# Expert layer of a two-layer transformer tower: first product with the units on partitions, its weights fetched per tile

**Profile.** How to read it: one execution, slowest core, us unless ns; L and a number is a source line. 1 busy time by engine, 2 the same in 40 slices (tenths; PEclk the granted TensorE clock), 3 DMA queues, 4 the chain that set the end, 5 groups by cost and what they waited for, 6 DMA issues and landing times. The chain is left out here.

```text
span 1375.4 us, 23247 instructions
## 1 busy us (share of the span) xinstructions
PE 1051.7 (76%) x7542; PEld 696.5 (51%) x7543; DVE 726.0 (53%) x1984; ACT 612.1 (45%) x1153; POOL 218.5 (16%) x321
## 2 busy tenths in 40 slices
PE   0005658888705499999999708699999998699998
PEld 0004523333505276676677507467777776445554
DVE  2357557777364422222222158488888886634432
ACT  2444316666401023323333235399999997322221
POOL 5002005333320122222222101030000000100000
PEclk9999959999955699999999959799999999899999
DMA  9962955300591101100111047742121000100000
GB/s 352 427 275 94 275 134 145 88 25 2 180 315 57 46 31 33 35 31 31 38 31 31 23 149 229 198 137 62 34 67 28 2 2 22 34 0 16 15 15 16
DMA packets 71419, 128.20 MB, mean 93 GB/s; under 512 B 18460, under 2 KB 58980, under 8 KB 68004
## 3 DMA queue, kind: packets, MB, share of 16 engines
q1 hardware_dynamic: 66820, 114.76, 26.0%
q0 software_dynamic: 4512, 12.33, 2.8%
HBM read 92.40 MB, written 34.47 MB: 92 GB/s over the span
## 5 line engine op out<-in xcount | busy, mean ns | idle before, releaser
L1041 ACT ACTIVATE attn_core_prob<-attn_core_neg,attn_core_row_min 128x512 f32<-128x512 f32 x256 | 176.7, 721 | 27.8 <-DVE attn_core_row_min L1085 25.9
L1085 DVE CUSTOM_DVE_ANT_0 attn_core_neg<-attn_core_ps_s,neg_rel 128x512 f32<-128x512 f32 x256 | 168.7, 685 | 32.3 <-PE attn_core_ps_s L985 32.2
L994 PE MATMUL attn_core_ps_t<-ident,attn_core_prob 128*128 128x128 f32 x1024 | 162.6, 282 | 12.1 <-ACT attn_core_prob L1041 12.0
L994 PEld LDWEIGHTS attn_core_ps_t<-ident,attn_core_prob 128*128 128x128 f32 x1024 | 118.3, 142 | 58.6 <-ACT attn_core_prob L1041 44.7
L1674 ACT ACTIVATE experts_h_t<-experts_ps_t,b1c 128x128 f32<-128x128 f32 x312 | 84.9, 383 | 136.1 <-PE experts_ps_t L1625 136.1
L1613 PE MATMUL experts_ps_h<-w_all,experts_x_t 128*128 x312 | 142.6, 600 | 1.2 <-ACT experts_x_t L1665 0.6
L1632 PE MATMUL experts_ps_y<-w_all,experts_h_t 128*128 x624 | 141.2, 379 | 2.1 <-ACT experts_h_t L1674 2.1
L879 DVE CUSTOM_DVE_ANT_0 attn_core_junk<-attn_core_ps_s,neg_causal 128x384 bf16<-128x384 f32 (+3 forms) x256 | 113.7, 486 | 43.0 <-PE attn_core_ps_s L754 41.8
L1632 PEld LDWEIGHTS experts_ps_y<-w_all,experts_h_t 128*128 128x128 f32 x624 | 115.6, 190 | 16.9 <-issue 2.8
L1699 DVE COPY experts_h<-experts_ps_h 128x512 f32<-128x512 f32 x78 | 54.0, 692 | 129.9 <-PE experts_ps_h L1613 129.9
L835 ACT ACTIVATE attn_core_prob_t<-attn_core_ps_t 128x1024 f32<-128x1024 f32 (+1 forms) x96 | 83.9, 878 | 68.5 <-PE attn_core_ps_t L778 67.3
(11 more groups left out here) (240 smaller groups left out, 1691.7 us busy)
## 6 DMA issues: line engine op xcount, KB each, us to landing
embed_ring<-in_L_tok_weight SPq DMA_DIRECT2D x16, 2000.0 KB, 14.9
w_all<-in_L_ffn_w SPq DMA_DIRECT2D x16, 1024.0 KB, 13.1
qk_scratch<-attn_qk_parts SPq DMA_DIRECT2D x32, 384.0 KB, 4.6
attn_q<-qk_scratch SPq DMA_DIRECT2D x6, 1536.0 KB, 10.3
attn_k<-qk_scratch SPq DMA_DIRECT2D x6, 1536.0 KB, 15.8
qk_scratch<-attn_qk_parts SPq DMA_DIRECT2D x32, 256.0 KB, 4.5
qk_scratch<-attn_qk_parts SPq DMA_DIRECT2D x32, 128.0 KB, 5.3
combine_y<-y_rows SPq DMA_DIRECT2D x4, 1024.0 KB, 10.0
```

Of the source, the lines that this page charges most:

```text
L994: last = nc.tensor.transpose(ps_t[slot][:, kt * P:(kt + 1) * P], prob[:, slot, kt * P:(kt + 1) * P], ident[:])
L1041: nc.scalar.activation(prob[:, slot, 0:width[i]], neg[:, slot, 0:width[i]], ACT.Exp, bias=row_min[:, slot:slot + 1], scale=-1.0).then_inc( ...
L1085: nc.vector.tensor_tensor_reduce(neg[:, slot, 0:width[i]], ps_s[n % 2][:, 0:width[i]], neg_bias[:, lo:lo + width[i]], 1.0, BIG, ALU.add, A ...
```

**Old kernel.**

| what | value |
|---|---|
| median of 3 runs | 1375.7 us (1375.25 to 1380.56) |
| the profiled execution | 1377.16 us, its span 1375.4 us |
| PE busy, share of the span | 1051.7 us, 76% |
| PEld busy | 696.5 us, 51% |
| DVE busy | 726.0 us, 53% |
| ACT busy | 612.1 us, 45% |
| DMA | 128.20 MB, mean 93 GB/s |
| mean granted TensorE clock | 0.922 |

**Reference program.**

```python
D, H, O, E, TOPK = (256, 1024, 256, 8, 2)
logits = x_flat @ gate_w.T + gate_b
probs = jax.nn.softmax(logits * ROUTE_SCALE, axis=-1)
topk_vals, topk_idx = jax.lax.top_k(probs, TOPK)
dense_gate = jnp.zeros((N, E), probs.dtype).at[jnp.arange(N)[:, None], topk_idx].set(topk_vals)
h = jax.nn.relu(jnp.einsum('nd,edh->neh', x_flat, w1) + b1)
y = jnp.einsum('neh,eho->neo', h, w2) + b2
out_flat = jnp.einsum('ne,neo->no', dense_gate, y)
```

**Patch.** The first product is made with the weights as the stationary operand, so that the hidden units come out on the partitions: 16 products of 128 rows in place of 4 of 512 units, and neither the 8 transposes nor VectorE's copies. Only the second weights (8 MB) are loaded ahead; SyncE fetches the 1 MB of first weights of each tile's expert by a DMA per tile, into two slots. The move of the turned input out of PSUM goes from ScalarE to VectorE, and the PSUM buffers for input, hidden units and output are doubled.

```diff
@@ -1530,7 +1530,7 @@
                 chain(v.tensor_copy(scatter_row[:], nt["target"][:]))
 
 
-def experts_stage(nc, name, ident, wts, b1c, b2, tile_expert, gather_row, scatter_row, x_rows, y_rows, weights_in,
+def experts_stage(nc, name, ident, w1, w2, b1c, b2, tile_expert, gather_row, scatter_row, x_rows, y_rows, weights_in,
                   weights_all):
 
 
@@ -1539,26 +1539,26 @@
 
     st = Stage(nc, name)
     n_tiles = tile_expert.shape[1]
-    HALF = 512
+    PER_BANK = HC // 2
     with st:
         x_in = st.sb("x_in", [P, 2, D], F32)
         x_t = st.sb("x_t", [P, 2, DC, P], F32)
-        h = st.sb("h", [P, 2, HIDDEN], F32)
         h_t = st.sb("h_t", [P, 2, HC, P], F32)
+        w1_of = st.sb("w1_of", [P, 2, DC, HIDDEN], F32)
         y = st.sb("y", [P, 2, D], F32)
         b2r = st.sb("b2r", [P, EXPERTS, D], F32)
-        ps_x = st.ps("x", [P, DC, P])
-        ps_h = [st.ps(f"h{i}", [P, HALF]) for i in range(2)]
-        ps_t = [st.ps(f"t{i}", [P, HC // 2, P]) for i in range(2)]
-        ps_y = st.ps("y", [P, D])
+        ps_x = [st.ps(f"x{s}", [P, DC, P]) for s in range(2)]
+        ps_h = [[st.ps(f"h{s}{i}", [P, PER_BANK, P]) for i in range(2)] for s in range(2)]
+        ps_y = [st.ps(f"y{s}", [P, D]) for s in range(2)]
         loaded = st.sem("loaded")
         x_loaded = [st.zero_sem(f"x_loaded{s}") for s in range(2)]
         x_ps, x_ready = st.sem("x_ps"), st.sem("x_ready")
         h_ps, h_ready = st.sem("h_ps"), st.sem("h_ready")
-        t_ps, t_ready = st.sem("t_ps"), st.sem("t_ready")
         y_ps, y_ready = st.sem("y_ps"), st.sem("y_ready")
         y_stored = [st.zero_sem(f"y_stored{s}") for s in range(2)]
-        w1, w2 = wts
+        w1_in = [st.zero_sem(f"w1_in{s}") for s in range(2)]
+        FIRST, LAST = 3, (n_tiles - 2) // 2 * 2 + 1
+        TURNS = (LAST - FIRST) // 2
 
         st.begin()
         with nc.Block() as block:
@@ -1566,6 +1566,21 @@
             def _(sp):
                 sp.dma_start(b2r[:], bass.AP(tensor=b2.tensor, offset=b2.offset, ap=[[0, P], [D, EXPERTS], [1, D]])
                              ).then_inc(loaded, 16)
+
+                def first_weights(t, s, free=True):
+                    e = sp.value_load(tile_expert[0:1, bass.ds(t, 1)], min_val=0, max_val=EXPERTS - 1)
+                    if not free:
+                        sp.wait_ge(h_ps, count(2 * t - 2))
+                    sp.dma_start(w1_of[:, s], w1[bass.ds(e, 1)].rearrange("a (c p) n -> p (a c) n", p=P)
+                                 ).then_inc(w1_in[s], 16)
+
+                for t in range(FIRST):
+                    first_weights(t, t % 2, t < 2)
+                with sp.Fori(1, TURNS + 1) as u:
+                    for s in range(2):
+                        first_weights(2 * u + s + 1, 1 - s, False)
+                for t in range(LAST, n_tiles):
+                    first_weights(t, t % 2, False)
 
             @block.gpsimd
             def _(pool):
@@ -1598,130 +1613,115 @@
                 def expert(t):
                     return pe.value_load(tile_expert[0:1, bass.ds(t, 1)], min_val=0, max_val=EXPERTS - 1)
 
-                def turn_x(t, s, u):
+                def turn_x(t, s, u, first=False):
                     pe.wait_ge(x_loaded[s], 16 * u + 16)
-                    pe.wait_ge(x_ready, count(t))
+                    if not first:
+                        pe.wait_ge(x_ready, count(t - 1))
                     for c in range(DC):
-                        last = nc.tensor.transpose(ps_x[:, c, :], x_in[:, s, c * P:(c + 1) * P], ident[:])
+                        last = nc.tensor.transpose(ps_x[s][:, c, :], x_in[:, s, c * P:(c + 1) * P], ident[:])
                     last.then_inc(x_ps, 1)
 
-                def hidden(t, s, e):
+                def hidden(t, s, u, first=False):
+                    pe.wait_ge(w1_in[s], 16 * u + 16)
                     pe.wait_ge(x_ready, count(t + 1))
-                    pe.wait_ge(h_ready, count(2 * t))
+                    if not first:
+                        pe.wait_ge(h_ready, count(t - 1))
                     for half in range(2):
-                        for c in range(DC):
-                            last = nc.tensor.matmul(
-                                ps_h[half][:], x_t[:, s, c, :],
-                                w1[:, bass.ds(e, 1), c, half * HALF:(half + 1) * HALF].rearrange("p a n -> p (a n)"),
-                                start=c == 0, stop=c == DC - 1)
+                        for m in range(PER_BANK):
+                            at = (half * PER_BANK + m) * P
+                            for c in range(DC):
+                                last = nc.tensor.matmul(
+                                    ps_h[s][half][:, m, :],
+                                    w1_of[:, s, c, at:at + P],
+                                    x_t[:, s, c, :], start=c == 0, stop=c == DC - 1)
                         last.then_inc(h_ps, 1)
 
-                def turn_h(t, s):
-                    pe.wait_ge(t_ready, count(t))
-                    for half in range(2):
-                        pe.wait_ge(h_ready, count(2 * t + half + 1))
-                        for m in range(HC // 2):
-                            at = (half * HC // 2 + m) * P
-                            last = nc.tensor.transpose(ps_t[half][:, m, :], h[:, s, at:at + P], ident[:])
-                        last.then_inc(t_ps, 1)
-
-                def output(t, s, e):
-                    pe.wait_ge(t_ready, count(t + 1))
-                    pe.wait_ge(y_ready, count(t))
+                def output(t, s, e, first=False):
+                    pe.wait_ge(h_ready, count(t + 1))
+                    if not first:
+                        pe.wait_ge(y_ready, count(t - 1))
                     for m in range(HC):
-                        last = nc.tensor.matmul(ps_y[:], h_t[:, s, m, :],
+                        last = nc.tensor.matmul(ps_y[s][:], h_t[:, s, m, :],
                                                 w2[:, bass.ds(e, 1), m, :].rearrange("p a n -> p (a n)"),
                                                 start=m == 0, stop=m == HC - 1)
                     last.then_inc(y_ps, 1)
 
                 pe.wait_ge(weights_in, weights_all)
-                turn_x(0, 0, 0)
-                hidden(0, 0, expert(0))
-                turn_x(1, 1, 0)
-                turn_h(0, 0)
-
-                with pe.Fori(0, (n_tiles - 2) // 2) as u:
+                turn_x(0, 0, 0, True)
+                turn_x(1, 1, 0, True)
+                hidden(0, 0, 0, True)
+                for t in range(1, FIRST):
+                    hidden(t, t % 2, t // 2, t < 2)
+                    turn_x(t + 1, (t + 1) % 2, (t + 1) // 2)
+                    output(t - 1, (t - 1) % 2, expert(t - 1), t < 3)
+                with pe.Fori(1, TURNS + 1) as u:
                     for s in range(2):
                         t = 2 * u + s + 1
-                        hidden(t, 1 - s, expert(t))
+                        hidden(t, 1 - s, u + s)
                         turn_x(t + 1, s, u + 1)
                         output(t - 1, s, expert(t - 1))
-                        turn_h(t, 1 - s)
-                for t in range((n_tiles - 2) // 2 * 2 + 1, n_tiles):
-                    hidden(t, t % 2, expert(t))
+                for t in range(LAST, n_tiles):
+                    hidden(t, t % 2, t // 2)
                     if t + 1 < n_tiles:
                         turn_x(t + 1, (t + 1) % 2, (t + 1) // 2)
                     output(t - 1, (t - 1) % 2, expert(t - 1))
-                    turn_h(t, t % 2)
                 output(n_tiles - 1, (n_tiles - 1) % 2, expert(n_tiles - 1))
 
             @block.scalar
             def _(act):
                 act.wait_ge(weights_in, weights_all)
 
-                def step(t, s):
-                    act.wait_ge(x_ps, count(t + 1))
-                    act.wait_ge(h_ps, count(2 * t))
-                    nc.scalar.activation(x_t[:, s, :, :], ps_x[:], ACT.Copy).then_inc(x_ready, 1)
-
-                def relu(t, s, after_first=True):
+                def relu(t, s, first=False):
                     e = act.value_load(tile_expert[0:1, bass.ds(t, 1)], min_val=0, max_val=EXPERTS - 1)
-                    if after_first:
+                    if not first:
                         act.wait_ge(y_ps, count(t - 1))
                     for m in range(HC):
-                        if m % (HC // 2) == 0:
-                            act.wait_ge(t_ps, count(2 * t + m // (HC // 2) + 1))
-                        last = nc.scalar.activation(h_t[:, s, m, :], ps_t[m // (HC // 2)][:, m % (HC // 2), :],
+                        if m % PER_BANK == 0:
+                            act.wait_ge(h_ps, count(2 * t + m // PER_BANK + 1))
+                        last = nc.scalar.activation(h_t[:, s, m, :], ps_h[s][m // PER_BANK][:, m % PER_BANK, :],
                                                     ACT.Relu, bias=b1c[:, bass.ds(e * HC + m, 1)])
-                    last.then_inc(t_ready, 1)
-
-
```

(62 more changed lines are left out.)

**Forecast.** TensorE was taken to bound the expert stage, about 8.0 us for each of 39 tiles. Steps -10, front -14, last tile -3 and start +1 us gave -26 us: 1350 us, between 1326 and 1371, chance of faster 0.87.

**Outcome.** New time over old: 0.971, so faster.

The changed kernel took 1337.3 us (median of 4, 1335.1 to 1338.8) against 1376.4 for the kernel before: the ratio is 0.971, with a 95% interval of 0.968 to 0.974, or 39 us less. The profiled execution took 1337.8 us with a span of 1336.0 us (1375.4 before).

A forecast was written before the change was run, and what follows sets the result against it.

The forecast's parts named there:

- The size of the new product: Expert stage, first product: 32 records at 0.13 us, 4.2 us a step; step 0.25 us shorter, 10 us over 39 tiles.
- The transposes: Expert stage: 8 transposes taken out of each step, counted at 1.01 us.
- The rival, loads that don't hide: Expert stage: loads not hidden under 128 columns, a record 0.16 us or more, 1387 us; chance of slower 0.06.
- The front: Ahead of the experts: 8 MB of weights empties SyncE's queue earlier, route stage some 9 us earlier; 14 us, at least 9.
- TensorE's part of it: Route stage: TensorE, then held by the normalised rows instead of late gate weights, gains about 5 us more.
- the fetch of 1 MB a step: Expert stage: a fetch takes 4.7 us, a slot is free some 11 us ahead of use, so it should stay hidden.
- The start of the stage: Start of the expert stage: the first tile's weights queue behind the 1 MB of bias rows, 1 us more.
- The last tile: End of the expert stage: no transposes, and its ReLU runs under the product before it, 3 us less.

**Why the direction was right and the sum a third too small.**

**The main cause.** The kernel got 39 us faster, and 27 of them are 37 steps of the expert stage at 7.24 us in place of 7.99; the last tile adds 3 us. TensorE works without a gap there, so a step is the sum of what it does: 8 transposes fell away (0.88 us) and the first product grew from 3.44 to 3.57 us. With 8 transposes put back into the changed kernel, and all else as it was, the step was 8.12 us and the kernel took 1369.6 us, 32 more than the 1337.3 of the change and only 9.7 less than the kernel before beside it (1379.2). With the new product and all weights loaded ahead it took 1342.2 us at the same step of 7.25 us, 36 us less than the kernel before beside it (1378.1).

**The size of the new product: the step that failed.** The forecast took 0.13 us for each of its 32 records, 4.2 us in all, and so only 10 us for all steps together. Measured are 0.112 us and 3.57 us, and 27 us. The 0.13 came from the gate product of the kernel before, 16 loads with 8 moving columns behind each in 2.34 us. The windows of that stretch show why that was too much (window, its length, busy time and count of PE, PEld, DVE, ACT, POOL, then the granted clock, DMA share and GB/s):

```profile
417.00:418.00 1.00, 1.00 (x8) 1.00 (x6) 0.00 (x0) 0.52 (x2) 0.00 (x0) 0.50 1.05 350
418.00:419.00 1.00, 1.00 (x11) 1.00 (x10) 0.00 (x0) 0.56 (x2) 0.00 (x0) 0.99 0.36 121
```

The first of these microseconds ran at a granted clock of 0.50 (1.2 GHz), the second at 0.99 (2.4 GHz). A run of 32 such loads wholly at 0.50 took 6.95 us, some 0.21 each. Of the 16, the first four started 0.21 us apart (417.02 to 417.88 us), and the other 12 took 1.32 us (to 419.20), 0.110 each, the pace that the new product then had. The expert steps run at a clock of 1.00, so the pace to take was that one. The transposes were mis-sized too, the other way: 1.01 us counted, the latency of the last one with it, but 0.88 from start to start. The forecast of the steps was 17 us too small and that of the front 4 us too large, so it is by luck that the sum is not further off.

**The rival, loads that don't hide.** It was said that a record would take 0.16 us or more if the weight loads didn't hide under products of only 128 columns. The record took 0.112 us, so that condition did not come about. The loads run beside the products: in the changed kernel TensorE's loads were busy for 37.5 of the 40 us from 480 to 520 us, and its products for all 40. But the moving columns don't set the pace at 128 or below: with only 64 moved through each first product a record took 0.110 us, and with 8 in the gate product 0.110 as well. Nor is it a cost that every record has. These float16 records of the route stage after, with loads of 128 columns and 39 moving ones, took 0.033 us each, and that at a granted clock of 0.50:

```profile
447.55 1.23 PE L1404 MATMUL route_ps_x<-route_token_in,route_x_t 128*128 128x39 f16 x32 [17.47 <-DVE route_x_t L1511]
448.61 0.70 PE L1407 MATMUL route_ps_x<-route_in_tile,route_x_t 128*128 128x39 f16 x16
```

The Trainium skill, page "TensorE: Matmul & The Clock Gate", section "LDWEIGHTS (loading the stationary operand)", gives a load the number of its columns over 1.2 in ns; by that a load of 128 columns is an estimated 107 ns. The pace of the float32 records at the full clock is near it (0.110 to 0.112 us); at half the clock they took 0.21. That it is the float32 load that sets the pace, and not another cost of a float32 record, no run separated: these loads were all 128 columns wide.

**The front: right in kind, 14 us forecast, 9.65 measured.** The forecast saw that SyncE was still issuing 16 MB of weights when VectorE had ended the projection, that the barrier waited for it, and that the route stage would start 9 us earlier with 8 MB. It started 8.4 us earlier. The kernel before with nothing changed but the place of the 8 issues took 1367.1 us, 9.6 less than 1376.4 and 11.0 less than the 1378.1 measured beside it. What was mis-sized is TensorE's part of it: the further 5 us that it was to gain were 1. It turned its first rows 13.6 us earlier (400.1 us against 413.8), but at the half clock, and kept it:

```profile
395.40:421.50 26.10, 20.93 (x98) 20.38 (x98) 11.67 (x48) 4.53 (x9) 6.63 (x17) 0.50 0.25 82
```

```profile
403.90:431.00 27.10, 17.58 (x98) 17.40 (x98) 11.63 (x48) 4.53 (x9) 6.56 (x17) 0.56 0.56 113
```

These are the same 98 records up to the logits, after and then before: 20.93 us of TensorE at a mean clock of 0.50 against 17.58 at 0.56. Before the change TensorE found its rows ready and ran on without a pause, and the clock rose for some 3 us; after it, it waits ahead of its first two groups of rows for VectorE (1.49 and 0.83 us), and the clock stayed at 0.50. From its first record to the logits it took 5.4 us longer, 3.35 of them in slower records and 2.05 in waits.

**The fetches and the start.** That the fetch of 1 MB a step stays hidden was right: a median of 5.0 us from issue to landing, and a step as short as with all weights loaded ahead, though the kernel moves 160.7 MB in place of 128.2. The start of the stage was forecast 1 us longer and was 2.3, from 21.6 to 23.9 us: with all weights loaded ahead the new form took 19.4 us there, and the fetches cost 4.5. Three loads of 1 MB share the DMA engines with the gathers of the first rows, which landed 8.3 us after their issue at worst, 2.8 in the median; with all weights loaded ahead it was 4.4 us at worst. Putting the loads in another order turned the first rows 1.5 us sooner, but the second tile then waited 2.71 us for its weights, and the time stayed at 1337.0 us. Earlier issues in front and a longer start together leave the fetch per tile ahead by about 5 us (1337.3 against 1342.2 with all weights loaded ahead).

**The last tile** was forecast at 3 us and gave 3.2: no transposes, and its ReLU runs under the second product of the tile before.

The measured sum is -27.3 - 3.2 - 9.65 + 2.3 - 1.5 = -39.4 us of the span. The last 1.5 us lie behind the expert stage, where nothing was changed; they are less than the 3.8 us between the four runs of the changed kernel, and their cause is open.

**What to carry to other kernels.**

Where TensorE is busy without a gap, making a product with the wanted axis on the partitions is worth the transposes that it saves: here 32 records of 128 columns cost only 0.13 us more than 8 of 512, and 8 transposes cost 0.88. Price a record from start to start, and only in a stretch whose granted clock is that of the place where it will run. And look at the queue of the engine that issues the prefetch: where that engine takes part in a barrier, the barrier waits for its last issue, so loads that aren't needed yet belong behind the small ones of the next stage. Here that was worth some 10 us.

**What the runs showed of the hardware.**

- A record of a float32 product with a 128x128 load took 0.112 us with 128 moving columns and 0.110 with 64, at the granted clock of 1.00; the records of the second product (256 columns) took 0.216. A float16 record with a load of the same shape and 39 moving columns took 0.033 us at a clock of 0.50.
- 16 issues of 1 MB kept SyncE's queue for 37.0 us and 8 for 18.7 us, 2.3 us an issue. It is no fixed price: the 8 loads of first weights, moved behind the route stage's stores, were issued in 8.5 us.
- Three loads of 1 MB in flight drew out the first gather's way to TensorE from 4.4 to 7.25 us.
- TensorE's earlier start in the route stage did not bring its work forward by as much: the same 98 records took 20.9 us at a mean granted clock of 0.50 and 17.6 at 0.56.
